# Edge products of two groups in four 32-row matmuls side by side, in a graph network step

### What is the reference?

```python
agg_edge = jax.ops.segment_sum(edge_attr, r_idx, num_segments=N_NODES)
collected = jnp.concatenate([x, agg_edge], axis=1)
h = jax.nn.silu(collected @ W1 + b1)      # (128 + 48) x 256
h = jax.nn.silu(h @ W2 + b2)              # 256 x 256
delta_u = h @ W3 + b3                     # 256 x 128
new_u = x[:, -OUT_DIM:] + delta_u
x_ = jnp.concatenate([x[:, :-OUT_DIM], new_u], axis=-1)
return x_
...
x = _layernorm(x + _L0_gnn_ref(x, edge_attr_48, edge_index, ...), axis=-1)
```

### Which lines change?

The 48 rows of edge sums of one group now fill 64 rows: the 48, and rows 32 to 47 once more. A group's operand has 128 rows: 64 of high parts (with their 16 repeated) and 64 that hold the rests. One full matmul of 128 rows against prepared weights gives high x high, rest x high, and high x rest for rows 32 to 47. What is left, high x rest for rows 0 to 31, is a product of 32 rows; two groups with two output halves each make four of them, and each is put at its own 32 rows of TensorE and its own bank (`layer_1_rest`, at every second step). Two of the four read a copy of the high part at other partitions (`agg_rest`), which two transfers make. For this the sums are loaded by two transfers a group (the second brings the repeated columns), one step earlier, turned one step earlier, and both high parts of a pair are made in the even step. The first layer has two pairs of banks in place of one; the third layer and the turned result share one bank. On ScalarE the copy of y moves in between the second silu of layer 2 and its high part; on VectorE the addition of x comes ahead of the edge rests, and the second half of h2's rest moves into the next step.

```diff
 GROUP = NODES_P * NODES_J
 TURN_ROWS = 64
-AGG_ROWS = TURN_ROWS + EDGE_DIM
-LOW, HIGH = slice(0, EDGE_DIM), slice(TURN_ROWS, AGG_ROWS)
+TILE_ROWS = 32
+TWICE = EDGE_DIM - TILE_ROWS
+assert EDGE_DIM + TWICE == TURN_ROWS
...
+    def agg_slot(self, k):
+
+        return 0 if (self.off + k) % 2 == 0 else 1 + (self.off + k) // 2 % 2
+
+    def landed(self, k, ring=RING, per=16):
+
+        return self.ring_no * (per * RING // ring) + per * ((self.off + k) // ring + 1)
...
-        w1e_hi, w1e_lo = sb("w1e_hi", [AGG_ROWS, HID], F32R), sb("w1e_lo", [AGG_ROWS, HID], F32R)
+        w1e = sb("w1e", [128, 3, HID], F32R)
+        w1e_rest = sb("w1e_rest", [128, HID], F32R)
+        minus_low, low_rows = sb("minus_low", [128, 2]), sb("low_rows", [128, 2])
...
-        agg_in = sb("agg_in", [NODES_P, AGG_RING // 2, NODES_J, 2 * TURN_ROWS])
-        aggT = sb("aggT", [AGG_ROWS, 2, GROUP], F32R)
+        agg_in = sb("agg_in", [128, AGG_RING // 2, NODES_J, 2 * TURN_ROWS])
+        aggT = sb("aggT", [128, 3, GROUP], F32R)
+        agg_rest = sb("agg_rest", [128, GROUP], F32R)
...
-        l1_both = ctx.enter_context(nc.psum_tensor("l1_both", [128, HALVES, 512], F32))
-        bank = [l1_both[:, 0, :], l1_both[:, 1, :]]
-        bank += [ctx.enter_context(nc.psum_tensor(f"bank{i}", [128, 512], F32)) for i in range(2, 8)]
-        l1_ps, l2_ps = bank[0:2], bank[2:4]
-        l3_ps, yT_ps, aggT_ps = bank[4], bank[5], bank[6]
+        l1_both = [ctx.enter_context(nc.psum_tensor(f"l1_both{d}", [128, HALVES, 512], F32)) for d in range(2)]
+        bank = [l1_both[k // 2][:, k % 2, :] for k in range(4)]
+        bank += [ctx.enter_context(nc.psum_tensor(f"bank{i}", [128, 512], F32)) for i in range(4, 8)]
+        l1_ps, l2_ps = (bank[0:2], bank[2:4]), bank[4:6]
+
+
+        l3_ps, yT_ps, aggT_ps = bank[6], bank[6], bank[7]
         t_row_ps, sums_ps = bank[0:4], bank[4:6]
-        l3_last, y_last = bank[0], bank[6]
+        l3_last, y_last = bank[0:2], bank[7]
...
-                if s.has(4):
-                    if s.has(4 - AGG_RING):
-                        sp.wait_ge(aggT_done, s.pairs(4 - AGG_RING))
-                    if not s.in_loop and s.group(4) == 0:
+                if s.has(5):
+                    if s.has(5 - AGG_RING):
+                        sp.wait_ge(aggT_done, s.pairs(5 - AGG_RING))
+                    if not s.in_loop and s.group(5) == 0:
                         sp.wait_ge(dve_setup, NEEDS_READY)
-                        sp.wait_ge(agg_cleared, 1)
-                    need = sp.value_load(tiles_needed[0:1, bass.ds(s.group(4), 1)], min_val=1, max_val=tiles)
+                        sp.wait_ge(weights_split, SPLITS)
+                    need = sp.value_load(tiles_needed[0:1, bass.ds(s.group(5), 1)], min_val=1, max_val=tiles)
                     sp.wait_ge(tiles_landed, need)
-                    at = s.slot(4, 2) * TURN_ROWS
-                    sp.dma_start(agg_in[:, s.slot(4, AGG_RING) // 2, :, at:at + EDGE_DIM],
-                                 table[bass.ds(s.first_node(4), GROUP), :]
-                                 .rearrange("(p j) c -> p j c", j=NODES_J))\
-                        .then_inc(agg_landed[s.slot(4, AGG_RING)], 16)
+                    at = s.slot(5, 2) * TURN_ROWS
+                    rows = table[bass.ds(s.first_node(5), GROUP), :].rearrange("(p j) c -> p j c", j=NODES_J)
+                    to = agg_in[0:NODES_P, s.slot(5, AGG_RING) // 2, :, at:at + TURN_ROWS]
+                    sp.dma_start(to[:, :, 0:EDGE_DIM], rows).then_inc(agg_landed[s.slot(5, AGG_RING)], 16)
+                    sp.dma_start(to[:, :, EDGE_DIM:], rows[:, :, TILE_ROWS:]).then_inc(agg_landed[s.slot(5, AGG_RING)], 16)
...
+            def copy_rest(s):
+
+                if s.has(2):
+                    sp.wait_ge(agg_hi_ready, s.done(3))
+                    if s.has(0):
+                        sp.wait_ge(rest_done, s.pairs(0))
+                    for d in range(2):
+                        at = edge_rows_of(d)[0]
+                        sp.dma_start(agg_rest[at + TILE_ROWS:at + 2 * TILE_ROWS, :].bitcast(F32),
+                                     aggT[at:at + TILE_ROWS, s.agg_slot(2 + d), :].bitcast(F32)).then_inc(rest_copied, 16)
+
+            def step_and_copy(s):
+                step(s)
+                if not s.in_loop and s.group(0) == -1:
+                    copy_rest(Step(0, -2, groups))
+                elif s.off % 2 == 0 and s.has(0):
+                    copy_rest(s)
+
+            node_steps(sp, step_and_copy)
...
+            parts = ((w1x_raw, w1x_hi[:], w1x_lo[:]), (w2_raw, w2_hi[:], w2_lo[:]),
+                     (w3_raw, w3_hi[:], w3_lo[:]), (w1e_raw, w1e[:], None))
             for raw, hi, lo in parts:
-                nc.gpsimd.tensor_copy(hi[:], raw[:]).then_inc(weights_split, 1)
-            pool.wait_ge(weights_split, 2 + len(parts))
-            for raw, hi, lo in parts:
-                nc.gpsimd.tensor_tensor(lo[:], raw[:], hi[:].bitcast(F32), ALU.subtract).then_inc(weights_split, 1)
+                nc.gpsimd.tensor_copy(hi, raw).then_inc(weights_split, 1)
+            pool.wait_ge(weights_split, 6)
+            pool.wait_ge(masks_made, 2)
+            for d in range(2):
+                nc.gpsimd.tensor_scalar(w1e[:, d, :], w1e[:, d, :].bitcast(F32), minus_low[:, d:d + 1], None, ALU.mult)\
+                    .then_inc(weights_split, 1)
+            for raw, hi, lo in (*parts[:3], (w1e_raw[:, 2, :], w1e[:, 2, :], w1e_rest[:])):
+                nc.gpsimd.tensor_tensor(lo, raw, hi.bitcast(F32), ALU.subtract).then_inc(weights_split, 1)
+            pool.wait_ge(weights_split, 8)
+            for d in range(2):
+                nc.gpsimd.tensor_tensor(w1e[:, d, :], w1e_raw[:, d, :], w1e[:, d, :].bitcast(F32), ALU.add)\
+                    .then_inc(weights_split, 1)
...
+            def turn_sums(s):
+
+                for k in (2, 3):
+                    pe.wait_ge(agg_landed[s.slot(k, AGG_RING)], s.landed(k, AGG_RING, per=32))
+                if s.has(1):
+                    pe.wait_ge(aggT_ready, s.done(1))
+                for j in range(NODES_J):
+                    last = nc.tensor.transpose(
+                        aggT_ps[0:2 * TURN_ROWS, j * NODES_P:(j + 1) * NODES_P],
+                        agg_in[0:NODES_P, s.slot(2, AGG_RING) // 2, j, :], ident[0:NODES_P, 0:NODES_P])
+                last.then_inc(aggT_done, 1)
+
+            pe.wait_ge(dve_setup, NEEDS_READY)
+            turn_sums(Step(0, -2, groups))
             sum_chunk(chunks - 2, 0)
             sum_chunk(chunks - 1, 1)
-            pe.wait_ge(dve_setup, NEEDS_READY)
-
-            pe.wait_ge(weights_split, 10)
+            pe.wait_ge(weights_split, SPLITS)
 
             def layer_1_nodes(s, m):
                 d = s.off % 2
                 cols = slice(m * 128, (m + 1) * 128)
-                o = l1_ps[m][:, 0:GROUP]
-                nc.tensor.matmul(o, w1x_hi[:, cols], x_hi[:, d, :], start=True, stop=False)
+                o = l1_ps[d][m][:, 0:GROUP]
+                nc.tensor.matmul(o, w1x_hi[:, cols], x_hi[:, d, :], start=(d == 0), stop=False)
                 nc.tensor.matmul(o, w1x_hi[:, cols], x_lo[:, d, :], start=False, stop=False)
                 nc.tensor.matmul(o, w1x_lo[:, cols], x_hi[:, d, :], start=False, stop=False)
 
             def layer_1_edges(s, m):
                 d = s.off % 2
-                cols = slice(m * 128, (m + 1) * 128)
-                o = l1_ps[m][:, 0:GROUP]
-                nc.tensor.matmul(o, w1e_hi[:, cols], aggT[:, d, :], start=False, stop=False)
-                nc.tensor.matmul(o, w1e_lo[:, cols], aggT[:, d, :], start=False, stop=True).then_inc(l1_done, 1)
+                nc.tensor.matmul(l1_ps[d][m][:, 0:GROUP], w1e[:, d, m * 128:(m + 1) * 128], aggT[:, s.agg_slot(0), :],
+                                 start=False, stop=True).then_inc(l1_done, 1)
+
+            def layer_1_rest(s):
+
+
+                pe.wait_ge(rest_copied, s.landed(0, 2, per=32))
+                for d in range(2):
+                    for m in range(HALVES):
+                        k = 2 * d + m
+                        rows = slice(k * TILE_ROWS, (k + 1) * TILE_ROWS)
+                        moving = aggT[rows, s.agg_slot(d), :] if m == 0 else agg_rest[rows, :]
+                        last = nc.tensor.matmul(l1_ps[d][m][:, 0:GROUP], w1e_rest[rows, m * 128:(m + 1) * 128], moving,
+                                                start=(d == 1), stop=False)
+                last.then_inc(rest_done, 1)
 
             def layer_3(s, at=None):
                 if s.has(-2):
 
                     d = s.off % 2
                     o = (l3_ps if at is None else at)[:, 0:GROUP]
-                    if at is None and s.has(-3):
+                    if at is None and s.has(-4):
+                        pe.wait_ge(y_rows_ready, s.done(-4))
+                    elif at is None and s.has(-3):
                         pe.wait_ge(yT_ready, s.done(-3))
                     for t in range(HALVES):
...
```

(154 more changed lines are left out.)

58 lines of the change are left out of this document (25 added, 33 removed).

### What did one profiled run look like?

How to read it: one execution, slowest core, us unless ns; L and a number is a source line. 1 busy time by engine, 2 the same in 40 slices (tenths; PEclk the granted TensorE clock), 3 DMA queues, 4 the chain that set the end, 5 groups by cost and what they waited for, 6 DMA issues and landing times.

```text
span 1536.9 us, 34086 instructions
## 1 busy us (share of the span) xinstructions
PE 1519.5 (99%) x7760; PEld 1292.3 (84%) x7760; DVE 1380.3 (90%) x3583; ACT 1334.9 (87%) x2162; POOL 937.3 (61%) x567
## 2 busy tenths in 40 slices
PE   8999999999999999999999999999999999999996
PEld 8998888888888888888888888888888888888885
DVE  6666899999999999999999999999999999899997
ACT  3337899999999999999999999999999999999997
POOL 5337788778878877887887888788777300000003
PEclk9999999999999999999999999999999999999999
DMA  9964355555555555555555555555545433333332
GB/s 302 334 187 83 57 96 98 93 101 93 99 94 100 93 97 94 102 94 97 94 100 93 100 93 101 93 99 93 101 92 100 88 92 82 90 84 91 83 84 81
DMA packets 339212, 163.16 MB, mean 106 GB/s; under 512 B 273410, under 2 KB 306400, under 8 KB 339180
## 3 DMA queue, kind: packets, MB, share of 16 engines
q1 hardware_dynamic: 172635, 152.02, 37.1%
q0 software_dynamic: 166400, 10.51, 13.5%
q10 hardware_dynamic: 145, 0.26, 0.0%
HBM read 81.66 MB, written 80.19 MB: 105 GB/s over the span
## 4 chain that ended last, share of the span: by engine, by line
PE 98%; DVE 1%; ACT 0%; DMA 0%; issue 0%; SPq 0%; DVEq 0%; ACTq 0%
PE bank L679 12%; PE bank L680 12%; PE bank L681 12%; PE l_both L651 6%; PE l_both L643 6%; PE l_both L652 6%; PE bank L664 6%; PE l_both L644 6%; PE bank L663 6%; PE l_both L645 6%; PE bank L665 6%; PE bank L692 6%; PE bank L592 5%; PE bank L726 3%; PE l_both L568 1%; PE bank L568 1%
## 5 line engine op out<-in xcount | busy, mean ns | idle before, releaser
L523 POOL DMA_INDIRECT node_sums<-sums_out,rows_out x400 | 843.2, 2108 | 218.5 <-issue 212.1
L1094 DVE TENSOR_TENSOR h_lo<-h,h_hi 128x500 fp32r<-128x500 f32 x400 | 270.0, 691 | 54.9 <-ACT h_hi L823 53.5
L680 PE MATMUL bank<-h_lo,w_hi 128*128 128x500 f32 x800 | 311.2, 389 | 0.0
L679 PE MATMUL bank<-h_hi,w_hi 128*128 128x500 f32 x800 | 311.2, 389 | 0.0
L681 PE MATMUL bank<-h_hi,w_lo 128*128 128x500 f32 x800 | 310.6, 388 | 0.0
L818 ACT ACTIVATE h<-bank,b_col 128x500 f32<-128x500 f32 x400 | 269.9, 675 | 39.0 <-PE bank L681 34.2
L1167 DVE TENSOR_TENSOR h_lo<-h,h_hi 128x1000 fp32r<-128x1000 f32 x200 | 240.9, 1205 | 27.3 <-ACT h_hi L864 22.7
L823 ACT ACTIVATE h_hi<-h 128x500 fp32r<-128x500 f32 x400 | 249.3, 623 | 17.9 <-ACT h L818 4.2
L855 ACT ACTIVATE h<-l_both 128x1000 f32<-128x1000 f32 x200 | 201.8, 1009 | 56.0 <-PE l_both L652 48.1
L864 ACT ACTIVATE h_hi<-h 128x1000 fp32r<-128x1000 f32 x200 | 207.2, 1036 | 2.5
L1138 DVE TENSOR_SCALAR out_rows<-y_rows,mean,rstd 125x128 f32<-125x128 f32 x573 | 200.7, 411 | 0.0
(11 more groups left out here) (126 smaller groups left out, 2870.6 us busy)
## 6 DMA issues: line engine op xcount, KB each, us to landing
x_in<-xT SPq DMA_DIRECT2D x200, 250.0 KB, 4.7
out<-out_rows SPq DMA_DIRECT2D x192, 250.0 KB
node_sums<-out_rows SPq DMA_DIRECT2D x30, 625.0 KB, 8.2
agg_in<-node_sums SPq DMA_DIRECT2D x200, 93.8 KB
edges<-edge_rows SPq DMA_DIRECT2D x50, 196.0 KB, 6.2
node_sums<-sums_out,rows_out POOLq DMA_INDIRECT x400, 4.4
out<-y_rows SPq DMA_DIRECT2D x7, 240.0 KB
yT<-target_rows SPq DMA_DIRECT2D x2, 195.3 KB
```

Of the source, the lines that this page charges most:

```text
L523: nc.gpsimd.indirect_dma_start(table, bass.IndirectOffsetOnAxis(ap=rows_out[:, b, u:u + 1], axis=0), sums_out[:, b, u, :], None, bounds_ch ...
L679: nc.tensor.matmul(o, w2_hi[:, t, cols], h1_hi[:, d, t, :], start=(t == 0), stop=False)
L680: nc.tensor.matmul(o, w2_hi[:, t, cols], h1_lo[:, d, t, :], start=False, stop=False)
L1094: nc.vector.tensor_tensor(h2_lo[:, d, m, :], h2[:, m, :], h2_hi[:, d, m, :].bitcast(F32), ALU.subtract).then_inc(h2_lo_ready, 1)
```

### How fast was the old version?

| | before |
|---|---|
| time, median of 3 (lowest to highest) | 1537.83 us (1537.38 to 1540.05) |
| the profiled execution's own time | 1538.73 us |
| its span | 1536.9 us |
| TensorE matmul busy | 1519.5 us (99%) |
| VectorE busy | 1380.3 us (90%) |
| ScalarE busy | 1334.9 us (87%) |
| GpSimd busy | 937.3 us (61%) |
| granted TensorE clock | 0.998 |
| DMA, mean over the span | 106 GB/s |

### What was predicted before the run?

TensorE was taken to bound the kernel where the change acts, busy 300.00 of 300 us. From 1538 us, 48 came off its stream and about 10 were given back, near 1499 us; range 1480 to 1532, faster 0.85.

### What happened to the run time?

The edit cost 1.3% of the run time.

| | before | after |
|---|---|---|
| time, median | 1537.74 us (4 runs, 1537.38 to 1540.05) | 1557.55 us (4 runs, 1554.52 to 1562.94) |
| ratio | | 1.0131, 95% interval 1.0107 to 1.0155 |
| the profiled execution's own time | 1538.73 us | 1555.63 us |
| its span | 1536.9 us | 1553.8 us |

The change made the kernel 1.3% slower, by 19.8 us in the medians and 16.9 us between the two profiled spans. The executions also spread more: 8 us from lowest to highest, where those of before lie within 3 us.

A forecast was written before the change was run, and what follows sets the result against it.

The forecast's parts named there:

- 48 us off TensorE's stream: TensorE in the loop: 0.48 us removed per pair of groups, 0.24 us per group, 48 us over 200 groups.
- 10 us given back in the loop: Loop: VectorE busy 97% at 6.74 us per group, its waits for ScalarE and closer ties return about 10 us.
- nothing for the start: The front, where sums are made: taken as unchanged but for small order changes, so no time was charged.
- four 32-row matmuls for 0.42 us a pair: TensorE, layer 1: four side by side, taken at 0.42 us, replace four of eight full edge matmuls (1.81 us) per pair.
- The bounds of the prediction: Four 32-row matmuls side by side: from one place in the stream, 0.23 us, to one with the pipeline emptied around it, 0.55.
- I charge neither: Two small transfers per pair have over a group's time to land; doubled gather meets DMA engines about half busy: no cost.
- the other limit, as forecast: VectorE in the loop: fills 6.54 of 6.98 us per group, and would be busy 97% at 6.74 us.
- the 32-row matmuls overlap: TensorE: overlap was assumed; the opposite case, no overlap plus emptying and y-bank waits, ends near 1570 us; slower had 0.11.
- the transposes cost what they did: TensorE: the transposes stay as they are, with no time added or removed.

### Why was the prediction wrong?

**The outcome.** Forecast were 1499 us (1480 to 1532) and a chance of 0.85 for faster; measured were 1557.55 us, 1.3% slower than 1537.74. The main cause of the slowing is the start of the node stage. There TensorE stood still for 14.14 us, waiting for the first copy of the high parts of the edge sums, and the first layer-1 silu came 14.0 us later than before; that of group 8 was 13.7 us later, of 16.9 us between the ends of the two profiled spans. The loop, in which the whole gain was expected, gave none: it ended 3 us behind, over 191 groups.

The forecast was missed by more than the slowing, 1557.55 against 1499 us, and by three steps of similar size. Its sum was 1538 - 48 + 10 (which is 1500): 48 us off TensorE's stream, 10 us given back in the loop, nothing for the start. In the two traces TensorE's stream saved about 26 us (22 us of the miss), the start cost 14 us, and the loop gave back about 28 us, not 10 (18 us of the miss): 191 groups times 0.13 us would have won 25, and it lost 3.

**The step that failed first: the start was called unchanged.** The prediction said that the front was "unchanged but for small order changes". The change loads (gathers) the edge sums one group earlier, and that put the x load of group 1 behind a gather that waits for the scatter (issued at 125.4 us instead of 111.5), and ScalarE makes the high parts only after rounding that x. The new copy of the high parts then stood behind two more gathers in SyncE's queue. With the first x loads of the changed kernel issued first and nothing else changed, the first silu stayed at 138.3 us; with the copy also moved ahead of the later gathers it came at 127.3 us instead of 138.7. That shows these two orders as the cause of the first wait. The second pair of groups then waited in turn, since its sums are turned to columns ahead of layer 2 of group 0: the silu of group 2 was 4.9 us earlier, and the time fell by 1.7 us (1555.81 us), less than its spread. That the start is the larger part of the slowing is read from the two traces and is not shown in time: no run gave the 14 us back. In the run with both orders mended the 4.9 us won at group 8 had shrunk to 1.3 us at group 32, so it stays possible that the loop behind it runs at a pace of its own while the scatter lasts and takes back what the start wins.

**The step that was mis-sized: four 32-row matmuls for 0.42 us a pair.** They run side by side, starting within 0.01 us. But the mean distances between starts are 0.32 us ahead of them and 0.42 behind them, and the two full matmuls that follow take 0.56 instead of 0.45. Against a stream without them that is 0.32 + 0.01 + 0.42 + 0.56 - 3 x 0.225, or 0.64 us a pair. The bounds of the prediction were 0.23 and 0.55. With only one of the four left the distances were the same (medians), so the 0.64 us is a fixed price of changing to 32 rows and back. This agrees in kind with the Trainium skill, TensorEngine Tiling (Array Packing), section Key Properties, by which a change of tiling mode drains TensorE. What the stream saved was then 0.90 - 0.64, or 0.26 us a pair and 26 us in all, not 48. This step alone would have left the time at 1522 us, inside the stated range.

**The step that failed in the loop: the new transfers were charged nothing, and only 10 us were given back.** The prediction said of the copies and the second gather "I charge neither". It looked at how busy the DMA engines were and at how long a transfer has to land, and did not add up the queue of SyncE, which issues them. Issues and register loads together took 3.4 us of SyncE a group before and 5.2 with a second gather per group and two copies per pair. Before, that queue waited for rows to store 102.9 us of 300; now it waited 12.0, and the issue of a store took 1.04 us on average instead of 0.31. VectorE, at 6.6 us of work in a step of 7, was the other limit, as forecast.

Three runs, all with the two orders of the start mended, bear on this. With one of VectorE's three scalings of output rows left out in the loop, the kernel took 1552.1 us, and TensorE then waited for the copies; with SyncE loading its wait count once per pair instead, it took 1553.9; with both 1543.4, 12.4 us under the 1555.8 with neither, where the two alone sum to 5.6. So relieving both at once helps where relieving one hardly does. That the two together hold the step is the best reading of this; the spread of the single runs (7 and 13 us) does not make the excess over the sum certain. What fills SyncE's queue is not settled either: with the loads halved its issues took 5.0 us a group instead of 4.0, so they stretch, and slow transfers may be the reason.

While the scatter runs, the changed kernel takes 7.05 us a group, 0.18 above the 6.87 that TensorE's stream needs by the distances (7.00 less 0.13). Once the scatter is over the step is 6.91, so there most of the gain does show. No run took the scatter away; its part is read from the times alone.

**What was right.** TensorE was the limit of the kernel before, the 32-row matmuls overlap, the transposes cost what they did, and costs outside TensorE took part of the gain back, as far as the direction goes. The size of that part, the start and the price of the 32-row matmuls were wrong.

**What stays open.** Of the start, 6 to 9 us were left at group 8 after both orders were mended (silu at 181.6 to 184.9 us in seven runs, 175.7 before). The scatter itself begins 1 to 3 us later in these runs (99.57 us before, 101.75 in the changed kernel), and the transposes that wait for the gather of group 3 began at 130.6 to 133.4 us, before the change at 128.5; which of the change's preparations delays them was not tried. What is left is also a matter of the clock: in the kernel before, TensorE's granted clock is 1.00 from 100 to 160 us, while in the run without the 32-row products of the first four groups it is 0.50 from 135 to 145 us, and TensorE waits 8.5 us in four waits from 125 to 140. The change also dropped four filler matmuls that the kernel before runs behind layer 1 of group 0 (`keep_awake`); no run put them back.

### What carries over to other kernels?

When an operation moves one step ahead in a software pipeline, walk the first two rounds, queue by queue: an in-order queue that gets a wait ahead of something the first round needs stalls everything, and the loop's steady picture says nothing of it. Before adding transfers, sum the issuing queue's time per step as for an engine, and not only the transfers' bytes and landing time; and take its issue times as a lower bound, since here they grew when more was issued. Splitting off small matmuls to run side by side pays only if what they replace is well above the fixed price of the change of tile size, so put as many of them as possible behind one change.

### What did the hardware show that was not expected?

- Going from full matmuls to 32-row ones and back cost 0.64 us with four of them and, by the same distances, with one.
- SyncE's issue of the same 250 KB store took 0.31 us (mean) while its queue had slack and 1.04 us (up to 2.24) once the second gathers and the copies were in it; after the scatter's end it was 0.55. With half of the register loads taken out it was 1.49.
- Reading one value from memory into a register took SyncE 1.26 us (median, up to 2.49) in the changed kernel and 1.74 us before (up to 2.43), more than issuing a gather of 500 rows (0.88).
- After 14.14 us without work TensorE's granted clock was 0.50, the 1.2 GHz level, and the first full matmuls of the node stage started about 0.42 us apart instead of 0.23, until about 141.3 us.
